# Edge attention on one core: shift operands in PSUM, sums normalised by batches

### Which function is being tuned?

```python
u = x @ W_u.T + b_u            # 625 x 8, one score per source and head
v = x @ W_v.T                  # 625 x 8, one per destination and head
e = leaky_relu(u[src] + v[dst], 0.2)
a = segment_softmax(e, dst)    # over the edges of one destination
x = x + segment_sum(a * x[src].reshape(-1, 32, 8), dst).reshape(-1, 256)
```

### Which lines change?

The 0.8 v term and the `low` operand of the shifts move from SBUF tiles into unused columns of PSUM's bank 3 (`PF` is PSUM as one row of 4,096 values). In `add_sums` eight finished sums are multiplied by their reciprocals in one product, written in place in PSUM; the result is added to X by runs of tiles of the same head, two or so a batch, instead of one multiply-and-add per tile.

```diff
-        v08, v4 = gate[:, 1], gate[:, 5]
+        v4 = gate[:, 5]
+        v08 = PF[0:TP, 1664:1664 + NT * NX].rearrange("p (t e) -> p t e", t=NT)
+        low = [PF[0:TP, 1712 + 8 * j:1712 + 8 * j + NT] for j in range(2)]
...
-                low = [col[:, 184 + 8 * j:184 + 8 * j + NT] for j in range(2)]
...
                     link(dve.reciprocal(rden, den))
+                    link(dve.tensor_tensor(y[:, j0:j1, 0:32], y[:, j0:j1, 0:32],
+                                           rden.unsqueeze(2).broadcast_to([TP, j1 - j0, 32]), ALU.mult))
                     xs = X[:, :, :].rearrange("p t (c h) -> p h t c", h=NX)
-                    for j in range(j0, j1):
+                    j = j0
+                    while j < j1:
                         h, t = divmod(8 * b + j, NT)
-                        ins = dve.scalar_tensor_tensor(xs[:, h, t], y[:, j, 0:32], gate_flat[:, 120 + j:121 + j], xs[:, h, t],
-                                                       ALU.mult, ALU.add)
+                        n_t = min(NT - t, j1 - j)
+                        ins = dve.tensor_tensor(xs[:, h, t:t + n_t], xs[:, h, t:t + n_t], y[:, j:j + n_t, 0:32], ALU.add)
+                        j += n_t
                     return ins
```

### Where does the old version spend its time?

One profiled execution on the slowest core, in us unless ns is written; L12 is line 12 of the kernel. 1 busy time (PEld: TensorE's weight loads), 2 busy tenths in 40 slices (PEclk: granted clock), 3 DMA queues, 4 the chain that ended last, 5 costly groups with the idle time before them and its releaser, 6 DMA issues.

```text
span 942.8 us, 15413 instructions
## 1 busy us (share of the span) xinstructions
PE 861.2 (91%) x5599; PEld 685.3 (73%) x5599; DVE 448.5 (48%) x1429; ACT 282.7 (30%) x629; POOL 184.3 (20%) x185
## 2 busy tenths in 40 slices
PE   6899998899999999899987768999999999899798
PEld 5776656799999877788866657778787654566665
DVE  7988765522222331632278986422435152431623
ACT  4211562222222104243247863323211211115210
POOL 2101000122221200045327762000100300000231
PEclk9999999999999999999998989999999999799999
DMA  8303002398895603259341000343200100302686
GB/s 310 143 1 95 1 0 56 92 331 320 322 333 196 234 1 134 55 197 321 110 161 78 1 2 1 104 167 142 90 1 1 34 0 1 135 22 113 217 345 243
DMA packets 28007, 120.41 MB, mean 128 GB/s; under 512 B 5401, under 2 KB 10032, under 8 KB 20132
## 3 DMA queue, kind: packets, MB, share of 16 engines
q1 hardware_dynamic: 22372, 104.40, 31.1%
q0 software_dynamic: 5280, 14.95, 4.7%
q10 hardware_dynamic: 285, 0.13, 0.1%
HBM read 106.11 MB, written 13.36 MB: 127 GB/s over the span
## 4 chain that ended last, share of the span: by engine, by line
PE 69%; DVE 16%; issue 5%; DMA 5%; ACT 3%; POOL 1%; DVEq 1%; SPq 1%; POOLq 0%; ACTq 0%
PE PS L839 8%; PE PS L485 5%; PE PS L854 5%; PE PS L906 4%; PE PS L497 4%; PE PS L571 4%; PE PS L890 4%; PE PS L1290 3%; PE PS L451 3%; PE PS L646 2%; PE PS L930 2%; PE PS L970 2%; DVE ring L2030 2%; PE PS L981 2%; DMA arena<-flat_rows,route 2%
## 5 line engine op out<-in xcount | busy, mean ns | idle before, releaser
L451 PE MATMUL PS<-const 128*128 128x128 f32 x630 | 80.1, 281 | 4.8 <-DVE X L1380 2.1
L839 PE MATMUL PS<-HT,ring 128*128 128x128 f32 x680 | 79.1, 275 | 3.3 <-DVE HT L1534 1.7
L451 PEld LDWEIGHTS PS<-const 128*128 128x128 f32 x630 | 75.2, 195 | 9.0 <-DVE X L1380 2.9
L839 PEld LDWEIGHTS PS<-HT,ring 128*128 128x128 f32 x680 | 78.4, 192 | 4.6 <-issue 3.9
L2767 POOL DMA_INDIRECT slot_rows<-ST,route x41 | 41.5, 1012 | 152.0 <-ACT ST L2479 90.2
L2705 POOL TENSOR_TENSOR col<-col,power 125x4 f32<-125x4 f32 (+2 forms) x13 | 11.9, 919 | 299.4 <-DVE col L1373 219.3
L2805 POOL TENSOR_TENSOR arena<-arena,ring 125x625 f32<-125x625 f32 x40 | 55.7, 1417 | 32.9 <-ACT arena L2567 28.7
L1946 DVE TENSOR_TENSOR HT<-HT,PS 128x256 f32<-128x256 f32 (+1 forms) x51 | 19.1, 377 | 88.6 <-ACT HT L2468 70.5
L646 PE MATMUL PS<-HT 125*128 125x126 bf16 x530 | 41.8, 231 | 6.5 <-DVE HT L1759 6.5
L854 PE MATMUL PS<-ring,HT 128*128 128x256 f32 x204 | 46.8, 380 | 0.0
L1071 PE MATMUL PS<-w,HT 125*64 125x125 f32 x400 | 29.4, 299 | 18.0 <-DVE w L2049 18.0
(11 more groups left out here) (480 smaller groups left out, 1688.5 us busy)
## 6 DMA issues: line engine op xcount, KB each, us to landing
ring<-in_experts SPq DMA_DIRECT2D x17, 1386.0 KB
ring<-in_experts SPq DMA_DIRECT2D x17, 768.0 KB, 6.8
ring<-in_experts SPq DMA_DIRECT2D x11, 1026.0 KB
arena<-in_experts SPq DMA_DIRECT2D x10, 1024.0 KB
ring<-in_experts SPq DMA_DIRECT2D x7, 1024.0 KB, 7.1
arena<-in_experts SPq DMA_DIRECT2D x6, 1026.0 KB
arena<-in_gnn SPq DMA_DIRECT2D x5, 1024.0 KB, 5.9
ring<-in_experts SPq DMA_DIRECT2D x8, 513.0 KB, 3.8
```

What stands on the lines that cost most here:

```text
L451: pe.matmul(PS[:, bank, at:at + 128], ident, ident, start=True, stop=True)
L839: mm = pe.matmul(PS[:, bank, at:at + SLOTS], both[:, j, k, m * 128:(m + 1) * 128], xs[0][i % 2][:, k, :], start=(k == 0), stop=(k == KD - 1))
```

### How fast was the old version?

| | |
|---|---|
| three runs, us | 943.07, 943.25, 945.99; median 943.25 |
| span of the profiled execution, us | 942.8 |
| PE, VectorE (DVE), ScalarE (ACT), GpSimd (POOL) busy | 91%, 48%, 30%, 20% |
| chain that ended last, by engine | PE 69%, DVE 16%, issue 5%, DMA 5%, ACT 3% |
| largest VectorE line in that chain | L2030 (`masked`), 2% |
| `count_edges`, L2049 | 40 operations, 31.7 us |
| `masked`, L2030 | 40 operations, 31.1 us |
| `add_sums`, L2061 | 40 operations, 7.7 us |

### Faster or slower?

The kernel now needs 0.99% less time.

The kernel takes 936.1 us after the change (median of 4; 935.66 to 936.82) against 944.19 us before, measured beside it (median of 4; 943.07 to 945.99). The ratio is 0.9901, 95% interval 0.9876 to 0.9926: about 8 us faster. The profiled execution took 936.82 us, its span is 935.0 us.

A forecast was written before the change was run, and what follows sets the result against it. VectorE was taken to bound layer 2's edge attention; 5.7 us from shifts and 2.2 from sums made about 8 us of VectorE time, about 6 of it counted on. Forecast 937.3 us, between 933.5 and 941.5.

The forecast's parts named there:

- VectorE sets the pace of the stage until about 561 us: Layer 2's edge attention, about 490 to 582 us: VectorE paces it, busy 31.27 of 32 us from 525 to 557.
- Two operands in SBUF wait for a GpSimd add, one does not: VectorE shifts: an operation reading two SBUF operands seems to wait until GpSimd's add ends; one reading PSUM does not.
- The shifts' term: Shifts of the seven whole heads: fourteen operations at 0.17 us cost 2.4 instead of 8.1 us, saving 5.7 on VectorE.
- The sums' term: Batches of eight sums: one product (0.45 us) and two additions (0.5) replace 1.52 us, saving 2.2 us over the stage.
- ScalarE becomes the next limit: Attention stage after the change: ScalarE, 4 us behind VectorE, limits next, so about 6 of about 8 us come off.
- TensorE paces the drain after 561 us: End of the attention stage: PE (TensorE) paces the drain after 561 us, one reason to count on only about 6 us.
- Later stages only start earlier: Everything behind layer 2's edge attention: later stages just start earlier.
- the strongest way to the other side: Product into PSUM and its link cost more than eight adds, shifts still wait: near 947 us; slower was given 0.06.

### Why the prediction came out right, and which of its terms did not

The main cause of the 8 us is that the two small VectorE operations of each shift no longer wait behind GpSimd's adds, and it is shown. With the shift operands in PSUM and nothing else changed the kernel fell to 0.9937 of its time (0.9911 to 0.9962), 5.1 us, and the attention stage from 92.0 to 85.7 us. With the new summing alone it fell to 0.9988 (0.9967 to 1.0008) and the stage to 91.0 us. The whole change gives 0.9901 (0.9876 to 0.9926) and 85.3 us. The two parts alone make 6.7 us by the medians, 1.4 less than both together; the intervals are wider than that.

**VectorE sets the pace of the stage until about 561 us: right in the main.** It was busy 31.27 of 32 us from 525 to 557 us. The two operations of the nine shifts (the first head's are done in two parts) took 6.1 us less in all with their operands in PSUM, and with that alone the stage up to the third batch of sums, behind the last shift, fell by 5.3 us, from 68.94 to 63.63. Not every part followed VectorE, though: from 495.6 to 499.3 us it stood idle for ScalarE.

**Two operands in SBUF wait for a GpSimd add, one does not: right.** With either operand alone put back into SBUF, only the operation that then reads two from SBUF waits, 744 or 749 ns on average, whichever it is and wherever it writes; the other takes 160 ns. In the kernel before, each of the eight long shift operations began inside a GpSimd add and ended within 0.04 us after the end of one. The Trainium skill says this in SBUF — State Buffer, section Who interferes with whom: a VectorE instruction with two SBUF inputs contends with a GpSimd instruction that reads SBUF, one with at most one SBUF input, outside the modes that use both ports, does not, and the ports that the two engines share are an exclusive lock, where issue order decides who blocks. The runs agree on VectorE's side: 0.17 us where the shift began first, the rest of the add where GpSimd did. No run shows GpSimd's side.

**The shifts' term, 5.7 us: right.** Their busy time over the seven whole heads fell from 8.1 to 2.3 us.

**The sums' term, half a microsecond a batch and 2.2 us in all: too large.** This is the step of the sum that missed. One batch before, and the same after:

```profile
525.90 1.52 DVE L2061 SCALAR_TENSOR_TENSOR X<-PS,gate,X 125x32 f32<-125x32 f32 x8
527.32 0.80 DVE L2049 TENSOR_TENSOR w<-PS,AT 125x625 f32<-125x625 f32 x1
```

```profile
525.68 0.43 DVE L2059 TENSOR_TENSOR PS<-PS,gate 125x256 f32<-125x256 f32 x1
526.15 0.69 DVE L2066 TENSOR_TENSOR X<-X,PS 125x160 f32<-125x160 f32 x2
526.75 0.81 DVE L2050 TENSOR_TENSOR w<-PS,AT 125x625 f32<-125x625 f32 x1
```

The product was as estimated, 0.43 us for 256 values. The two additions were taken for 0.5 us and show 0.69 us, and two of the four batches of eight need three additions, 0.75 us. What counts is the time until VectorE can begin its next operation, which overlaps the last one's end: the eight additions held it for 1.42 us (525.90 to 527.32), not 1.52, and product and additions hold it for 1.07 us (525.68 to 526.75), not 1.0. That is 0.35 us a batch, and 0.31 where three additions are needed. The last two sums even take longer, 0.96 us from their start to the layer norm's against 0.88, since a product and an addition of 0.23 and 0.27 us stand there in place of two additions of 0.45 together. All in all it saved some 1.5 us of VectorE time, where 2.2 was counted (1.3 over the four batches of eight, and 0.2 for the batch of six). With the new summing alone the stage fell by 1.0 us, all of it behind the start of the third batch; no run shows the saving of the first two batches come off the stage.

**ScalarE becomes the next limit, so about 6 of the 8 us saved on VectorE come off the time: the size came out, the limit is shared.** VectorE has saved about 7.3 us of operations (5.8 and 1.5) and the stage 6.7 us. The 6 was partly luck: the 4 us by which ScalarE lay behind VectorE (27.08 against 31.27 us busy) are those of a 32 us window, while the 8 us are those of the whole stage, so they do not give it. The chain of work that ended last does run mostly over ScalarE's operations after the change, from 512.6 to 522.3 us, where the chain before left them at 516.0. From 522 to 530 us it follows GpSimd's adds:

```profile
512.65 0.80 ACT arena L2580
...
521.61 0.72 ACT arena L2572
...
522.44 0.62 POOL arena L2810
523.07 0.87 issue
523.93 0.55 POOL arena L2810
524.48 0.93 issue
525.41 0.48 POOL arena L2810
...
528.34 1.55 POOL arena L2810
```

There GpSimd's five adds of a head, one behind the other, are what the next masks and exponentials wait for. GpSimd was the engine that the prediction had put last by its busy time. Behind that VectorE and TensorE set the pace again.

**TensorE paces the drain after 561 us: right, but the drain was taken as given, and it became shorter.** The drain is the last part of the stage, when all scores are masked and TensorE's sums run out. From the third batch of sums to the end the stage fell from 23.08 to 20.38 us. Of these 2.70 us, 2.14 lie between the third batch and the fourth (from TensorE's first sums at 561.81 to 573.59 before, 557.34 to 566.98 after), where no shift and no batch of sums stands. TensorE had waited 4.70 us for VectorE before, at the end of the last shift, and 2.20 us after; these are its next instructions before, and then after:

```profile
561.81 2.35 PE L1071 MATMUL PS<-w,HT 125*64 125x125 f32 x20 [4.70 <-DVE w L2049]
564.10 2.46 PE L1056 MATMUL PS<-const,arena 125*125 125x125 f32 x10
```

```profile
557.34 1.29 PE L1073 MATMUL PS<-w,HT 125*64 125x125 f32 x20 [2.20 <-DVE w L2050]
558.56 1.36 PE L1058 MATMUL PS<-const,arena 125*125 125x125 f32 x10
```

The granted clock was 0.50 from 562 to 567 us before, the lower of its two levels (1.2 GHz, not 2.4), and 1.00 there after. So the larger part of what the drain gave goes with the clock and not with the operations saved. That the shorter wait kept the clock up is not shown: with the shift operands alone moved, TensorE waited only 2.56 us, and ten of its next matmuls still took 2.46 us. The slow runs also come at other places in other executions. After the change the twenty matmuls at 541.90 us took 1.82 us and the ten behind them 2.43, and the stage up to the third batch took 64.91 us, 1.3 more than with the shifts alone, though its sums are shorter. So one or two microseconds of any one stage length go with TensorE's clock, and the nearness of 6.7 to 6 us is partly luck.

**Later stages only start earlier: not quite.** The two spans differ by 7.8 us, 6.7 us of them in the stage. Behind the stage the kernel after took 359.6 us, the kernel before 360.6, though the change touches nothing there. With the shifts alone this part took 355.9 us, and 359.7 to 360.3 in the other three variants, so a microsecond is within what it varies by. What was named as the strongest way to the other side, a product in PSUM that costs more than the eight additions, did not happen: it costs 0.43 us and the batch is shorter.

### What carries over to other kernels?

A tiny VectorE operation that lasts many times its usual span while the engine is counted as busy can be a wait in disguise: compare its end with the ends of GpSimd's instructions. If they agree, move one of its two SBUF operands to PSUM; each operation that keeps two in SBUF goes on waiting. Fixing only one of a pair mostly hands the wait to the other: over the seven whole heads the pair then took 6.3 us, against 8.1 us with all operands in SBUF and 2.3 us with one operand of each operation in PSUM. Merging small operations is worth what the queue shows, not the sum of their durations: eight additions of 272 ns ran in 1.52 us.

### What did the runs show that was not expected?

The wait is not divided between two operations: with one operand moved, the one that still has two in SBUF averaged 744 to 749 ns, more than either had before (650 and 495 ns). In the kernel before, four of the five short second operations of the whole heads came right behind a first that had already waited out the add.

The additions to X are slower per value than the product in PSUM. From 32 to 160 values they go from 211 to 449 ns, 1.86 ns a value; the product goes from 0.23 us for 64 values to 0.43 us for 256, about 1.04 ns. The features of a head lie 8 floats apart in X; whether that stride is the reason was not tried.
